# A gated cross-attention block with routed experts: normalisations moved from VectorE to GpSimd, and other positions in a written order

## The chip, the cores and the metric

The kernel runs on the 8 cores of one Trainium2 chip. Each core computes 2 of the 16 batch elements, 512 tokens, and holds all weights; the cores don't talk to each other. The metric is the device time of the slowest core, in microseconds.

## The reference

```
x = x + tanh(g_xattn) * attention(layernorm(x), ctx, ctx)     # 8 heads, each over 32 rows of one batch element
x = x + tanh(g_ffn) * ffn(layernorm(x))

attention(q, k, v):  qh = q.reshape(b*8, 32, 512); kh = k.reshape(b*8, 32, 512); vh = v.reshape(b*8, 32, 512)
    s = softmax(einsum('bdm,bdn->bmn', qh, kh) / sqrt(32), axis=-1);  einsum('bmn,bcn->bcm', s, vh)

ffn(x):  gate = x @ Wg + bg; the 6 largest of 8 gates, softmax over them, times the routed mask -> weight w of experts 0..5
    routed = sum_e w_e * ((silu(x @ Wgate_e + bgate_e) * (x @ Wup_e + bup_e)) @ Wdown_e + bdown_e)    # hidden 256
    shared = silu(x @ Ws_up + bs_up) @ Ws_down + bs_down                                              # hidden 512
    routed + shared

layernorm(x) = (x - mean) / sqrt(var + 1e-5)
```

Per core there are 16 heads (2 batch elements of 8), each with a 512x512 matrix of scores over the feature axis.

## The kernel before

The 512 tokens are 4 groups of 128 rows; a group is 4 heads of 32 rows. float32 products are made from rounded parts: a value is split in a high part (what the float32r format keeps) and a low part (the rest), and high x high, high x low and low x high are added.

For the scores of a head the three products are stacked along the contraction: `kst` holds K high, K high, K low (96 rows) and `qst` Q high, Q low, Q high. Per group ScalarE writes the high parts into `prep`, GpSimd the low parts, and SP's queue copies them into the stacks with 6 DMAs per head (`restack`). For group 0 the stacks are filled by engines and by DMAs from the same parts, head by head (the pieces `stack`); head 0 comes first. The two stacks and the two `prep` tiles alternate by group.

A head takes four chunks of 128 columns. `score` is one matmul per chunk; VectorE takes its row maximum (L672). `shift` puts the four maxima as a 97th row into the stack, so that the second matmul of the same product (`probT`) gives shifted, transposed scores; ScalarE takes the exponential (L561). GpSimd adds chunks 0 to 2 of a head (`presum`, L471 and L475). Per group there follow the sums of the denominators (`den`, two parts; part 1 needs the presums), four `value` pieces, `sums`, `denT` and `denB` (reciprocals, transposed and spread), `resid` (attention result into x; GpSimd adds for groups 0 to 2, VectorE for group 3), `stat2` (statistics on VectorE, the power -0.5 on GpSimd, L483), `scale2` (the second layer norm into `n2`, VectorE, L701), `norm2` (its transpose on TensorE) and `low2`. The first layer norm of a group is `stat1` and `prep` (VectorE, L659, into `qn`, for group 1 into `n2`).

After attention comes the feed-forward part: `upS`, `upG` and `upU` products, evaluation (`evS`, `evR`) and `down` products, all with weights that are split just before use (`split`: high part ScalarE, L591, low part GpSimd, L489). An `upS` piece has two halves; its half over groups 0 and 1 can run early and fills the gap in which the last groups are normalised.

The order is written out by hand. `plan()` builds one list of pieces; each engine walks this same list, takes its own part of each piece, and executes it strictly in order, with waits on semaphores between the engines. The list has a slot for each of the 64 score chunks and 30 more. Constants say in which slot a piece stands: `TAILS` (14 steps of each group, counted from the group's last exponentials), `VALS_AT`, `STAT_AT`, `PREP_AT`, `STACKS`, `SPLITS`, `UP_FILL` and so on. `FILLS` and `WARM` place matmuls on zeros that compute nothing, ahead of the first score (28) and between the pieces (14). SP has its own order: restacks by head, and weight loads ahead of a head that `SUP_LD`, `SMALL_LD` and `EXP_LD` give.

The orders that matter for the edits, before: a presum of a group's first head waits until the denominators two groups back are done (`wait(pool, pd_done, g)`); `prep` of group 2 and 3 waits until the previous use of `qn` is over; `scale2` waits for the previous `norm2`.

Of the kernel before, what the change touches and what calls it, by code (L numbers as in the profile page):

```python
# [29 lines left out]
HR = 32  # L30
# [27 lines left out]
TAILS = ((1, 0, 2, 2, 9, 12, 7, 9, 11, 12, 17, 19, 20, 21),  # L58
# [15 lines left out]
ROWS_AT = (4, 5)  # L74
SMALL_LD = 8
SUP_LD = 11
# [90 lines left out]
def build(nc, x, ctx_in, g_xattn, g_ffn, Wg, bg, Wgate, bgate, Wup, bup, Wdown, bdown,  # L167
# [8 lines left out]
    with ExitStack() as es:  # L176
# [91 lines left out]
        stk0 = [sem(f"stk0_{j}") for j in range(HG)]  # L268
        stk_dma = [sem(f"stk_dma{j}") for j in range(HG)]
# [17 lines left out]
        N_ENGINE = [5] + [3] * (HG - 1)  # L287
        N_DMA = [1] + [3] * (HG - 1)
# [38 lines left out]
        def _(sp):  # L327
# [20 lines left out]
            for j in range(HG):  # L348
                rows = slice(HR * j, HR * j + HR)
                sp.dma_start(kst[0][2 * HR:STACK, j, :].bitcast(F32), prep[0][rows, KL, :].bitcast(F32))\  # L350
                    .then_inc(stk_dma[j], 16)
                if j > 0:
                    sp.dma_start(kst[0][HR:2 * HR, j, :].bitcast(F32), prep[0][rows, KH, :].bitcast(F32))\
                        .then_inc(stk_dma[j], 16)
                    sp.wait_ge(qh_rdy, 1)
                    sp.dma_start(qst[0][2 * HR:STACK, j, :].bitcast(F32), prep[0][rows, QH, :].bitcast(F32))\
                        .then_inc(stk_dma[j], 16)
# [60 lines left out]
        def _(pool):  # L418
# [24 lines left out]
            ev = 0  # L443
            for piece in seq:
                kind = piece[0]
                if kind == "stat1":
# [4 lines left out]
                    if g > 0:  # L451

                        pool.wait_ge(kh_rdy, g + 1)
                        gp.tensor_tensor(to[:, KL, :], ct[:, g, :], to[:, KH, :].bitcast(F32), ALU.subtract)\
                            .then_inc(k_rdy, 1)
                elif kind == "prep":
                    g = piece[1]
                    to = prep[g % 2]
                    if g > 0:

                        pool.wait_ge(qh_rdy, g + 1)
                        gp.tensor_tensor(to[:, QL, :], normed(g)[:], to[:, QH, :].bitcast(F32), ALU.subtract).then_inc(q_rdy, 1)
                elif kind == "presum":
# [35 lines left out]
        def _(act):  # L499
            ev = 0  # L500
            for piece in seq:
                kind = piece[0]
                if kind == "stat1":
                    g = piece[1]
                    act.wait_ge(ld_c[g], 16)
                    if g == 2:
                        for j in range(HG):
# [9 lines left out]
                elif kind == "stack":  # L517
                    j = piece[1]
                    rows = slice(HR * j, HR * j + HR)
                    if j > 0:  # L520
                        nc.scalar.activation(kst[0][0:HR, j, :], ct[rows, 0, :], ACT.Copy).then_inc(stk0[j], 1)
                    act.wait_ge(qn_rdy, 1)
                    for q in ((0, 2) if j == 0 else (0,)):
                        nc.scalar.activation(qst[0][HR * q:HR * q + HR, j, :], qn[rows, :], ACT.Copy).then_inc(stk0[j], 1)
# [97 lines left out]
        def _(dve):  # L622
# [18 lines left out]
            for piece in seq:  # L641
                kind = piece[0]
                if kind == "stat1":
                    g = piece[1]
                    dve.wait_ge(ld_x[g], 16)
                    stats(xa[:, g, :], mv1, ve1, float(HR), ln1_mv)
                    if g == 0:

                        dve.wait_ge(kh_rdy, 1)
                        v.tensor_tensor(prep[0][:, KL, :], ct[:, 0, :], prep[0][:, KH, :].bitcast(F32), ALU.subtract)\  # L650
                            .then_inc(k0_rdy, 1)
                elif kind == "prep":
# [7 lines left out]
                elif kind == "stack":  # L660

                    j = piece[1]
                    rows = slice(HR * j, HR * j + HR)
                    dve.wait_ge(qh_rdy, 1)
                    v.tensor_tensor(qst[0][HR:2 * HR, j, :], qn[rows, :], prep[0][rows, QH, :].bitcast(F32), ALU.subtract)\
                        .then_inc(stk0[j], 1)
# [359 lines left out]
```

## Time and profile before

| | us |
|---|---|
| median of 3 runs | 241.5 (240.87 to 241.6) |
| profiled execution | 241.5 |
| its span on the slowest core (core 3) | 239.7 |
| spans of the 8 cores | 236.6 to 239.7 |
| busy: TensorE, VectorE, ScalarE, GpSimd | 221.1, 122.7, 110.1, 135.7 |

Attention and the second layer norm fill the first 111 us, the feed-forward part the rest. The page in 40 equal slices of 6 us:

```profile
PE   8969999998999919899999899999999999999994
DVE  2798786866768780454179154431441243134304
ACT  3687786874689724530554233332433233333100
POOL 4225767974669954700465858566656755665220
PEclk9996799999999985999999999999999999999999
```

Each digit is the busy share in tenths, in the last line the clock that TensorE was granted. PE is TensorE, DVE VectorE, ACT ScalarE, POOL GpSimd. A busy TensorE isn't TensorE at its peak: a matmul counts from its start to its modelled end.

### The profile page before, as it was taken

The page shows a single profiled execution, that of the slowest core. Times are in us where ns is not written, and L with a number is a line of the kernel's source. Part 1 is how long each engine was busy: PE and PEld are TensorE (multiplying, and loading weights), DVE is VectorE, ACT ScalarE, POOL GpSimd, SP SyncE. Part 2 cuts the span into 40 slices and gives each one's busy share as a digit, 9 for nine tenths or more (in the row PEclk, how much of TensorE's full clock was granted, in tenths as well). Part 3 has the DMA queues.
Part 4 walks back from the last instruction along what each step waited for, and adds up shares of the span by engine and source line. Part 5 has one row for each costly group of instructions (what it writes and reads, how often), then busy time and mean ns, then how long its engine had stood idle before and what let it go on. Part 6 is the DMA issues. An engine that isn't in the chain of part 4 may idle for free. (4 is left out here: it accounts for less than half of the span.)

```text
span 239.7 us, 3419 instructions; the slowest of 8 cores (236.6 to 239.7 us)
## 1 busy us (share of the span) xinstructions
PE 221.1 (92%) x1209; PEld 150.2 (63%) x1209; DVE 122.7 (51%) x207; ACT 110.1 (46%) x192; POOL 135.7 (57%) x124
## 2 busy tenths in 40 slices
PE   8969999998999919899999899999999999999994
PEld 2425544543553414358777688888888888888883
DVE  2798786866768780454179154431441243134304
ACT  3687786874689724530554233332433233333100
POOL 4225767974669954700465858566656755665220
PEclk9996799999999985999999999999999999999999
DMA  6366413475436000839997000000000000000004
GB/s 159 95 175 175 108 25 99 101 210 145 107 98 213 0 3 0 261 99 268 315 295 257 1 3 0 0 0 0 3 0 0 0 3 0 0 0 0 3 0 175
DMA packets 15624, 20.34 MB, mean 85 GB/s; under 512 B 2700, under 2 KB 8872, under 8 KB 15608
## 3 DMA queue, kind: packets, MB, share of 16 engines
q1 hardware_dynamic: 15608, 20.13, 28.9%
q8 instruction: 10, 0.16, 0.3%
q14 instruction: 6, 0.05, 0.1%
HBM read 13.68 MB, written 1.05 MB: 61 GB/s over the span
## 5 line engine op out<-in xcount | busy, mean ns | idle before, releaser
L672 DVE TENSOR_REDUCE negmax<-ps_s 128x1 fp32r<-128x512 f32 x64 | 42.2, 687 | 13.6 <-PE ps_s L849 13.0
L489 POOL TENSOR_TENSOR arena<-probs,arena 128x512 fp32r<-128x512 f32 x30 | 38.7, 1292 | 17.2 <-ACT arena L591 17.2
L591 ACT ACTIVATE arena<-probs 128x512 fp32r<-128x512 f32 x30 | 19.0, 634 | 55.6 <-PE ps_s L792 21.8
L561 ACT ACTIVATE probs<-ps_t 128x512 f32<-128x512 f32 x64 | 36.6, 595 | 16.6 <-PE ps_t L870 16.1
L849 PE MATMUL ps_s<-arena 96*128 96x512 f32 x64 | 32.2, 504 | 3.6 <-DVE negmax L672 2.2
L494 POOL TENSOR_TENSOR arena<-hv,arena 128x512 fp32r<-128x512 f32 x16 | 21.2, 1323 | 24.5 <-DVE arena L777 24.5
L471 POOL TENSOR_TENSOR sdn_raw<-probs 128x512 f32<-128x512 f32 x16 | 20.4, 1273 | 17.7 <-ACT probs L561 16.4
L870 PE MATMUL ps_t<-arena 97*128 97x512 f32 x64 | 28.3, 444 | 1.1 <-ACT arena L553 0.7
L849 PEld LDWEIGHTS ps_s<-arena 96*128 96x128 f32 x64 | 12.9, 202 | 18.1 <-issue 8.3
L790 PE MATMUL ps_t<-xt,arena 128*128 128x512 f32 (+1 forms) x64 | 23.6, 369 | 0.5 <-ACT hv L610 0.5
L790 PE MATMUL ps_s<-xt,arena 128*128 128x512 f32 (+1 forms) x64 | 23.4, 365 | 0.1
L791 PE MATMUL ps_s<-xt,arena 128*128 128x512 f32 (+1 forms) x64 | 23.2, 363 | 0.0
L792 PE MATMUL ps_t<-xt,arena 128*128 128x512 f32 (+1 forms) x64 | 23.2, 363 | 0.0
L791 PE MATMUL ps_t<-xt,arena 128*128 128x512 f32 (+1 forms) x64 | 23.2, 362 | 0.0
L792 PE MATMUL ps_s<-xt,arena 128*128 128x512 f32 (+1 forms) x64 | 23.2, 362 | 0.0
L475 POOL TENSOR_TENSOR sdn_raw<-sdn_raw,probs 128x512 f32<-128x512 f32 x16 | 20.5, 1278 | 1.3
L767 DVE SCALAR_TENSOR_TENSOR hv<-ps_s,bias,wb 128x512 f32<-128x512 f32 x6 | 4.5, 750 | 31.6 <-PE ps_s L792 31.6
L882 PE MATMUL ps_v<-probs,vt 128*32 128x512 f32 x128 | 18.1, 659 | 1.0 <-DVE rb L686 1.0
L870 PEld LDWEIGHTS ps_t<-arena 97*128 97x128 f32 x64 | 13.2, 207 | 6.8 <-ACT arena L553 2.7
L767 DVE SCALAR_TENSOR_TENSOR hv<-ps_t,bias,wb 128x512 f32<-128x512 f32 x6 | 4.5, 750 | 24.2 <-PE ps_t L792 24.2
L773 DVE SCALAR_TENSOR_TENSOR hv<-tn,hv 128x512 f32<-128x512 f32 x16 | 12.1, 754 | 7.2 <-ACT hv L610 6.7
L790 PEld LDWEIGHTS ps_t<-xt,arena 128*128 128x128 f32 x64 | 12.1, 188 | 2.9 <-issue 1.0
(158 smaller groups left out, 410.3 us busy)
## 6 DMA issues: line engine op xcount, KB each, us to landing
arena<-arena SPq DMA_DIRECT2D x82, 64.0 KB, 2.0
probs<-in_L_ffn_Wgate SPq DMA_DIRECT2D x5, 512.0 KB, 10.6
probs<-in_L_ffn_Wup SPq DMA_DIRECT2D x5, 512.0 KB, 11.6
probs<-in_L_ffn_Wdown SPq DMA_DIRECT2D x5, 512.0 KB, 12.0
xa<-in_x SPq DMA_DIRECT2D x4, 256.0 KB, 2.9
ct<-in_ctx SPq DMA_DIRECT2D x4, 256.0 KB, 4.3
sup_raw<-in_L_ffn_Ws_up SPq DMA_DIRECT2D x1, 1024.0 KB, 8.3
sdn_raw<-in_L_ffn_Ws_down SPq DMA_DIRECT2D x1, 1024.0 KB, 7.8
```

The costliest lines, as they stand in the source:

```text
L471: gp.tensor_tensor(presum[:, j, :], probs[:, g % 2, j, 0, :], probs[:, g % 2, j, 1, :], ALU.add)\
L475: gp.tensor_tensor(presum[:, j, :], presum[:, j, :], probs[:, g % 2, j, c, :], ALU.add)\
L489: gp.tensor_tensor(shaped(w_slot(u)[:, 1, :], src), src, shaped(w_slot(u)[:, 0, :], src).bitcast(F32), ALU.subtract).then_inc(wlo_rdy, 1)
L494: gp.tensor_tensor(h_slot(ev)[:, 1, :], hv[:, ev % 2, :], h_slot(ev)[:, 0, :].bitcast(F32), ALU.subtract).then_inc(lo_rdy, 1)
L561: nc.scalar.activation(probs[:, g % 2, h % HG, c, :], ps_t[c % 2][:], ACT.Exp).then_inc(t_free, 1)
L591: nc.scalar.activation(shaped(w_slot(u)[:, 0, :], src), src, ACT.Copy).then_inc(whi_rdy, 1)
L672: v.tensor_reduce(negmax[:, h % 2, c:c + 1], ps_s[c % 2][:], axis=AX.X, op=ALU.max, negate=True)\
L790: mm(dst, stat(0), mov(0), start=first, stop=False)
L791: mm(dst, stat(0), mov(1), start=False, stop=False)
L792: return mm(dst, stat(1), mov(0), start=False, stop=last)
L849: mm(ps_s[c % 2][:], qst[g % 2][0:STACK, j, c * P:(c + 1) * P], kst[g % 2][0:STACK, j, :], start=True, stop=True).then_inc(s_full, 1)
L870: mm(ps_t[c % 2][:], kst[g % 2][0:AUG, j, c * P:(c + 1) * P], qst[g % 2][0:AUG, j, :], start=True, stop=True).then_inc(t_full, 1)
```

## The change

All normalisations but the very first (`prep` of group 0) go from VectorE to GpSimd, under the same piece: `prep` of groups 1 to 3 and `scale2` of all four groups. Also moved from VectorE to GpSimd are the low parts of group 0's queries for heads 1 to 3 (`stack`); head 0's stays on VectorE. For head 0 the copy of K low into the stack is made by ScalarE instead of a DMA. And nearly all constants of the order are others: among them `TAILS`, with `scale2` of groups 0, 1, 2 in slots 41, 62, 82 of the list, `norm2` in 42, 70, 83 and `split` 5 in 81 (before: `scale2` in 42, 61 and 76, `split` 5 in 65).

```diff
-TAILS = ((1, 0, 2, 2, 9, 12, 7, 9, 11, 12, 17, 19, 20, 21),
-         (1, 0, 3, 6, 8, 12, 3, 3, 10, 14, 18, 22, 28, 28),
-         (1, 5, 3, 6, 11, 11, 5, 5, 13, 14, 19, 21, 23, 25),
-         (3, 0, 5, 0, 1, 7, 5, 9, 12, 17, 18, 19, 19, 22))
-VALS_AT = (2, 23, 35, 64)
-STAT_AT = (10, 26)
-PREP_AT = (1, 24, 31)
-STACKS = (32, 3, 5, 6)
-SMALL = 28
-BIAS = 53
-ZERO = 72
-DERIVE = 84
-SPLITS = (54, 54, 56, 57, 61, 65)
-UP_FILL = (85, 92, 84, 83)
-WARM = 28
-FILLS = (0, 0, 1, 3, 3, 5, 5, 6, 8, 11, 13, 15, 17, 24)
-ROWS_AT = (4, 5)
-SMALL_LD = 8
-SUP_LD = 11
+TAILS = ((2, 0, 2, 4, 4, 10, 4, 11, 12, 14, 16, 18, 19, 22),
+         (2, 2, 2, 4, 7, 13, 4, 11, 13, 14, 16, 23, 31, 32),
+         (1, 1, 3, 2, 5, 16, 7, 9, 10, 16, 16, 27, 28, 30),
+         (1, 1, 2, 6, 14, 17, 6, 11, 15, 17, 22, 22, 22, 22))
+VALS_AT = (0, 29, 55, 60)
+STAT_AT = (8, 28)
+PREP_AT = (0, 24, 34)
+STACKS = (31, 4, 6, 8)
+SMALL = 27
+BIAS = 51
+ZERO = 77
+DERIVE = 87
+SPLITS = (55, 56, 56, 58, 64, 81)
+UP_FILL = (88, 93, 89, 92)
+WARM = 35
+FILLS = (33, 4, 4, 3, 32, 30, 0, 11, 77, 28, 12, 6, 14, 21, 146, 149, 228, 215, 207, 205, 214, 199)
+ROWS_AT = (4, 4)
+SMALL_LD = 7
+SUP_LD = 4
...
             sp.wait_ge(k0_rdy, 1)
-            for j in range(HG):
+            for j in range(1, HG):
...
 # GpSimd
                 elif kind == "prep":
                     if g > 0:
-
+                        if g == 2:
+                            pool.wait_ge(stk0[HG - 1], N_ENGINE[HG - 1])
+                            pool.wait_ge(low_rdy, HG - 1)
+                        elif g == 3:
+                            pool.wait_ge(q_rdy, 2)
+                        pool.wait_ge(ln1_rs, g + 1)
+                        gp.tensor_scalar(normed(g)[:], xa[:, g, :], mv1[:, 0:1], rs1[:], ALU.subtract, ALU.mult)\
+                            .then_inc(qn_rdy, 1)
                         pool.wait_ge(qh_rdy, g + 1)
                         gp.tensor_tensor(to[:, QL, :], normed(g)[:], to[:, QH, :].bitcast(F32), ALU.subtract).then_inc(q_rdy, 1)
+                elif kind == "stack" and piece[1] > 0:
+                    j = piece[1]
+                    rows = slice(HR * j, HR * j + HR)
+                    pool.wait_ge(*before)
+                    pool.wait_ge(qh_rdy, 1)
+                    gp.tensor_tensor(qst[0][HR:2 * HR, j, :], qn[rows, :], prep[0][rows, QH, :].bitcast(F32), ALU.subtract)\
+                        .then_inc(low_rdy, 1)
+                    pool.wait_ge(low_rdy, j)
...
+                elif kind == "scale2":
+                    g = piece[1]
+                    pool.wait_ge(ln2_rs, g + 1)
+                    if g > 0:
+                        pool.wait_ge(m_full, misc[("norm2", g - 1)][0] + 1)
+                    else:
+                        pool.wait_ge(q_rdy, 1)
+                    gp.tensor_scalar(n2[:], xa[:, g, :], mv2[:, 0:1], rs2[:], ALU.subtract, ALU.mult).then_inc(n2_rdy, 1)
...
 # ScalarE
+                    if g == 0:
+                        act.wait_ge(k0_rdy, 1)
+                        nc.scalar.activation(kst[0][2 * HR:STACK, 0, :], prep[0][0:HR, KL, :].bitcast(F32), ACT.Copy)\
+                            .then_inc(stk0[0], 1)
                     act.wait_ge(qn_rdy, g + 1)
+                    if g == 0:
+                        for q in (0, 2):
+                            nc.scalar.activation(qst[0][HR * q:HR * q + HR, 0, :], qn[0:HR, :], ACT.Copy).then_inc(stk0[0], 1)
                     nc.scalar.activation(prep[g % 2][:, QH, :], normed(g)[:], ACT.Copy).then_inc(qh_rdy, 1)
...
 # VectorE
-                    if g == 2:
-                        dve.wait_ge(stk0[HG - 1], N_ENGINE[HG - 1])
-                    elif g == 3:
-                        dve.wait_ge(q_rdy, 2)
-                    dve.wait_ge(ln1_rs, g + 1)
-                    v.tensor_scalar(normed(g)[:], xa[:, g, :], mv1[:, 0:1], rs1[:], ALU.subtract, ALU.mult).then_inc(qn_rdy, 1)
+                elif kind == "prep" and piece[1] == 0:
+                    dve.wait_ge(kh_rdy, 1)
+                    v.tensor_tensor(prep[0][:, KL, :], ct[:, 0, :], prep[0][:, KH, :].bitcast(F32), ALU.subtract)\
+                        .then_inc(k0_rdy, 1)
+                    dve.wait_ge(ln1_rs, 1)
+                    v.tensor_scalar(qn[:], xa[:, 0, :], mv1[:, 0:1], rs1[:], ALU.subtract, ALU.mult).then_inc(qn_rdy, 1)
+                    dve.wait_ge(stk0[0], N_ENGINE[0] - 2)
+                    v.tensor_tensor(qst[0][HR:2 * HR, 0, :], qn[0:HR, :], qst[0][0:HR, 0, :].bitcast(F32), ALU.subtract)\
+                        .then_inc(stk0[0], 1)
...
-                elif kind == "scale2":
-                    g = piece[1]
-                    dve.wait_ge(ln2_rs, g + 1)
-                    if g > 0:
-                        dve.wait_ge(m_full, misc[("norm2", g - 1)][0] + 1)
-                    else:
-                        dve.wait_ge(q_rdy, 1)
-                    v.tensor_scalar(n2[:], xa[:, g, :], mv2[:, 0:1], rs2[:], ALU.subtract, ALU.mult).then_inc(n2_rdy, 1)
```

A fill position above 93 lies behind the list and places nothing, so there are 14 fillers in both kernels.

## Rows read from the trace of the kernel before

**Rows 1.** Windows, core 3: us, busy us (instructions) per engine, granted clock, DMA.
```profile
160.00:180.00 20.00, 20.00 (x90) 16.53 (x89) 7.16 (x12) 7.12 (x12) 12.29 (x10) 1.00 0.00 1
...
20.00:80.00 60.00, 57.48 (x369) 28.79 (x367) 43.36 (x79) 45.58 (x82) 45.03 (x39) 0.94 0.46 122
84.20:88.90 4.70, 0.00 (x0) 0.00 (x0) 4.62 (x3) 0.89 (x2) 3.14 (x3) 0.91 0.00 0
89.00:95.20 6.20, 6.20 (x27) 2.47 (x27) 0.00 (x0) 2.32 (x5) 2.50 (x2) 0.52 0.01 3
```
**Rows 2.** Timeline of VectorE: start us, us, instruction.
```profile
80.79 6.83 DVE L701 TENSOR_SCALAR n<-xa,mv,rs 128x512 f32<-128x512 f32 x1
```
**Rows 3.** Timeline of GpSimd beside it, first and last of six.
```profile
79.92 1.28 POOL L489 TENSOR_TENSOR arena<-sup_raw,arena 128x512 fp32r<-128x512 f32 x1
...
86.07 1.26 POOL L471 TENSOR_TENSOR sdn_raw<-probs 128x512 f32<-128x512 f32 x1
```
**Rows 4.** The normalisations by line, core 4 and core 3: min/median/max ns.
```profile
L701 DVE TENSOR_SCALAR n<-xa,mv,rs x4: 536/546/6883, 56.1 to 109.0; 128x512 f32<-128x512 f32 x4
...
L659 DVE TENSOR_SCALAR qn<-xa,mv,rs x3: 541/1352/1400, 6.5 to 43.0; 128x512 f32<-128x512 f32 x3
```
**Rows 5.** Timeline of TensorE around the last scores and the last norm.
```profile
82.13 0.40 PE L849 MATMUL ps_s<-arena 96*128 96x512 f32 x1
...
83.67 0.47 PE L870 MATMUL ps_t<-arena 97*128 97x512 f32 x1
88.97 0.58 PE L858 MATMUL ps_m<-ident_r,negmax 128*1 128x128 f32 x4 [4.82 <-DVE negmax L672]
...
98.08 2.78 PE L882 MATMUL ps_v<-probs,vt 128*32 128x512 f32 x24 [1.03 <-DVE rb L686]
...
106.20 0.38 PE L790 MATMUL ps_t<-xt,arena 128*128 128x256 f32 x1
...
110.50 0.28 PE L792 MATMUL ps_s<-xt,arena 128*128 128x256 f32 x1
...
111.09 0.63 PE L928 MATMUL ps_m<-ident,n 128*128 128x128 f32 x4 [0.31 <-DVE n L701]
```
**Rows 6.** Groups by line, 0 to 112 us: busy us, mean ns, idle before.
```profile
L561 ACT ACTIVATE probs<-ps_t 128x512 f32<-128x512 f32 x64 | 36.6, 595 | 16.6 <-PE ps_t L870 16.1
...
L475 POOL TENSOR_TENSOR sdn_raw<-sdn_raw,probs 128x512 f32<-128x512 f32 x16 | 20.5, 1278 | 1.3
...
L429 POOL MEMSET hv<- 1x512 f32 x1 | 0.5, 514 | 0.0
```
**Rows 7.** Timeline of TensorE: a den piece, the wait before denT 1.
```profile
57.13 1.06 PE L895 MATMUL ps_d<-sdn_raw,ones_v 128*32 128x512 f32 x8
59.00 0.63 PE L909 MATMUL ps_m<-ident,dsb 128*128 128x128 f32 x4 [0.81 <-ACT dsb L567]
```
**Rows 8.** Timeline: statistics on VectorE, zeroing on ScalarE.
```profile
99.33 0.69 DVE L635 BATCH_NORM_STATS2 st<-xa 128x6 f32<-128x512 f32 x1 [1.40 <-POOL xa L480]
...
98.09 0.64 ACT L532 ACTIVATE wst<-ident 128x512 fp32r<-128x512 f32 x1
```
**Rows 9.** Timeline of GpSimd: a first presum, a power.
```profile
58.37 1.27 POOL L471 TENSOR_TENSOR sdn_raw<-probs 128x512 f32<-128x512 f32 x1 [1.41 <-ACT probs L561]
...
109.81 0.55 POOL L483 TENSOR_TENSOR rs<-ve,mhalf 128x1 f32<-128x1 f32 x1 [8.69 <-DVE ve L638]
```
**Rows 10.** Timeline of TensorE at the start: warm turns, first scores.
```profile
1.19 8.66 PE L814 MATMUL ps_v<-still 128*128 128x512 bf16 x28 [1.19 <-DVE still L631]
...
9.93 0.59 PE L849 MATMUL ps_s<-arena 96*128 96x512 f32 x1
...
14.34 0.49 PE L849 MATMUL ps_s<-arena 96*128 96x512 f32 x1 [1.43 <-DVE arena L665]
```
**Rows 11.** SP: the 1 MB load; time to landing of the restack copies.
```profile
46.58 0.58 SPq L396 DMA_DIRECT2D sup_raw<-in_L_ffn_Ws_up  x1
...
DMA to landing us min/median/max: 2.0/2.0/6.9
```

More of the change, by code:

```diff
@@ L286, in build @@
         N_SMALL = 10
[L287 to L288 removed]
+        N_ENGINE = [6] + [2] * (HG - 1)
+        N_DMA = [0] + [3] * (HG - 1)
         def exp_raw(e):
@@ L351, in _ @@
                     .then_inc(stk_dma[j], 16)
[L352 to L357, printed above, removed]
+                sp.dma_start(kst[0][HR:2 * HR, j, :].bitcast(F32), prep[0][rows, KH, :].bitcast(F32))\
+                    .then_inc(stk_dma[j], 16)
+                sp.wait_ge(qh_rdy, 1)
+                sp.dma_start(qst[0][2 * HR:STACK, j, :].bitcast(F32), prep[0][rows, QH, :].bitcast(F32))\
+                    .then_inc(stk_dma[j], 16)
             def restack(g, j):
@@ L443, in _ @@
             ev = 0
+            before = (consts, 1)
             for piece in seq:
@@ L455, in _ @@
                             .then_inc(k_rdy, 1)
+                        before = (k_rdy, g)
                 elif kind == "prep":
@@ L459, in _ @@
                     if g > 0:
+                        if g == 2:
[6 more added lines that the diff above has]
+                            .then_inc(qn_rdy, 1)
                         pool.wait_ge(qh_rdy, g + 1)
                         gp.tensor_tensor(to[:, QL, :], normed(g)[:], to[:, QH, :].bitcast(F32), ALU.subtract).then_inc(q_rdy, 1)
+                        before = (q_rdy, g)
+                elif kind == "stack" and piece[1] > 0:
[6 more added lines that the diff above has]
+                    pool.wait_ge(low_rdy, j)
                 elif kind == "presum":
@@ L476, in _ @@
                             .then_inc(pre_done, 1)
+                    before = (pre_done, h * (NC - 2) + c)
                 elif kind == "resid" and piece[1] < G - 1:
@@ L506, in _ @@
                     if g == 2:
-                        for j in range(HG):
+                        for j in range(1, HG):
                             act.wait_ge(stk_dma[j], 16 * N_DMA[j])
@@ L520, in _ @@
                     if j > 0:
[L521 to L524, printed above, removed]
+                        for dst, src in ((kst, ct[rows, 0, :]), (qst, qn[rows, :])):
+                            nc.scalar.activation(dst[0][0:HR, j, :], src, ACT.Copy).then_inc(stk0[j], 1)
                 elif kind == "init":
@@ L645, in _ @@
                     dve.wait_ge(ld_x[g], 16)
+                    wait(dve, qn_rdy, g)
                     stats(xa[:, g, :], mv1, ve1, float(HR), ln1_mv)
[L647 to L652, printed above, removed]
-                    g = piece[1]
-                    if g == 2:
-                        dve.wait_ge(stk0[HG - 1], N_ENGINE[HG - 1])
-                    elif g == 3:
-                        dve.wait_ge(q_rdy, 2)
-                    dve.wait_ge(ln1_rs, g + 1)
-                    v.tensor_scalar(normed(g)[:], xa[:, g, :], mv1[:, 0:1], rs1[:], ALU.subtract, ALU.mult).then_inc(qn_rdy, 1)
[L660 to L666, printed above, removed]
+                elif kind == "prep" and piece[1] == 0:
[7 more added lines that the diff above has]
+                        .then_inc(stk0[0], 1)
                 elif kind == "score":
@@ L692, in _ @@
                     dve.wait_ge(x2_rdy, g + 1)
+                    wait(dve, n2_rdy, g)
                     stats(xa[:, g, :], mv2, ve2, 1.0, ln2_mv)
-                elif kind == "scale2":
-                    g = piece[1]
-                    dve.wait_ge(ln2_rs, g + 1)
-                    if g > 0:
-                        dve.wait_ge(m_full, misc[("norm2", g - 1)][0] + 1)
-                    else:
-                        dve.wait_ge(q_rdy, 1)
-                    v.tensor_scalar(n2[:], xa[:, g, :], mv2[:, 0:1], rs2[:], ALU.subtract, ALU.mult).then_inc(n2_rdy, 1)
                 elif kind == "low2":
@@ L844, in _ @@
                         pe.wait_ge(stk0[j], N_ENGINE[j])
-                        pe.wait_ge(stk_dma[j], 16 * N_DMA[j])
+                        wait(pe, low_rdy, j)
+                        wait(pe, stk_dma[j], 16 * N_DMA[j])
                     elif c == 0:
```

1 line of the change is left out of this document (added).

## The prediction

> **What bounds the kernel now.** I read the windows of the slowest core first. From 160 us on TensorE is busy for the whole of each 20 us window at full clock, and nothing there is edited; so this stage keeps its length. From 20 to 80 us TensorE is busy for 57.48 of 60 us [rows 1]. The reader should see that attention is already near TensorE's own length: at most 2.5 us of idle time can be won there. One stretch is different: from 84.20 to 88.90 TensorE does nothing, and from 89.00 to 95.20 it is busy all the time, but at a granted clock of 0.52, its lower level [rows 1].
>
> The cause stands in the timelines. VectorE's normalisation of group 1 for the second layer norm starts at 80.79 and takes 6.83 us, and only then come the row maxima that stand behind it [rows 2]. Meanwhile GpSimd runs six instructions back to back, from 79.92 until the last, started at 86.07, is over at 87.33 [rows 3]. The same form takes 0.54 us elsewhere, and core 4 shows the same maximum (6883 ns): this is no accident of one core. Two of VectorE's three normalisations into qn also took 1.35 to 1.40 instead of 0.54 [rows 4]. So a VectorE instruction of this form, one that reads and writes SBUF, is held while GpSimd is busy, and a backlog on GpSimd multiplies the hold.
>
> The Trainium skill, "SBUF — State Buffer", section "Who interferes with whom", says that such an instruction and GpSimd share a port pair and that whoever issues first has it for its whole instruction. By this rule VectorE would get the pair after one GpSimd instruction, and this stall would be worth about 1 us and not 6. The trace disagrees on that length: six went by [rows 2, 3]. The sums below use the measured length.
>
> **What the stall costs.** TensorE issues the last score at 82.13 and the last matmul before the gap at 83.67, and continues at 88.97 after 4.82 us of idle time, released by the row maximum [rows 5]. The change takes seven normalisations of VectorE away, this one too, so the gap goes: −4.8. The 6.2 us at half clock that follow it held work that takes about 3.1 at full clock: −3.1. The idle 1.03 at 98.08 follows from the same lateness: −1.0. All three lie on TensorE's queue, which is filled from there to the end.
>
> **What comes instead, after the last score.** Let T be its issue (82.13 before). The landmark at the other end is the transpose of the last group's second norm, at 111.09 [rows 5], 28.96 after T. All behind it keeps its order.
> - Behind T, eight exponentials are left, one by one on ScalarE at 0.595 each [rows 6], with a shift, a residual scale and a weight split (about 0.6 each) between: T+7.1. Before, value matmuls stood between them and filled the waits; now the probability matmuls stand in a row. TensorE issues the last of these at about T+6.3, then norm2 of group 1 (0.4), value (2,3), den (3,0), value (3,0), den (3,1), value (3,1) at 1.0 each (a piece is 8 records, 1.06, and the next may start 1.0 after it [rows 7]) and denT: T+12.3.
> - GpSimd needs some 1.24 us per instruction in a row [rows 3]. It waits at presum (12,1) for den (2,1), at T−4.1, then has ten operations of 1.24 and one normalisation: T+9.3. TensorE wants this at T+9.7: no wait, with 0.4 us to spare.
> - Then norm2 of group 2 waits. GpSimd: residual add to T+10.6; VectorE's statistics 0.69 and three small ones (1.2 in all [rows 8]) to T+11.8; the power 0.55 [rows 9] to T+12.4. Now split 5 stands ahead of the normalisation (position 81 against 82). Its first half is on ScalarE behind the sums (T+11.4) and the zeroing, which is two of 0.64 [rows 8] and a short one: ready at T+13.3. GpSimd's split ends at T+14.6, the normalisation at T+15.4. TensorE has been idle since T+12.3: +3.2.
> - Transpose, value (3,2), denB, value (3,3): T+19.2. Three half products cover 4.4 us, as from 106.20 to 110.50 and one matmul [rows 5]: T+23.6. Beside them runs the chain of the last residual (product and sum 0.69 each, statistics 1.2, power 0.55, with hand-overs 3.3, then the normalisation) ends at about T+23.3. Landmark: T+23.6. Against 28.96 that is −5.4.
>
> **GpSimd's price for one normalisation.** No row shows it. Below: a memset over 512 elements, 0.51; above: a two-input operation of 512, 1.28 [rows 6]. It has one input, and of arithmetic in GpSimd's rows only two-input operations have this size; I take 0.75. The Trainium skill, "GPSIMD Engine Reference", section "4.1 Engine selection", has one-input work at "roughly line-rate", which would be about VectorE's own price: the three places where it counts would give back some 0.6 us together.
>
> **What moves T.**
> - Work now ahead of T: value (2,2) (1.0) and vals 3 (0.36), less denT of group 2 (0.4): +1.0. Of the 14 fillers eight, not five, stand behind score 8: +0.4 (some lie in idle time).
> - A new wait at position 42. GpSimd's presum (8,1) waits for den (1,1), as it does now: the den at 57.13 ends at 58.19, GpSimd starts at 58.37 [rows 7, 9]. The normalisation of group 0 is now queued behind this presum on GpSimd, and norm2 of group 0 stands on TensorE two matmuls behind the den. So 0.2 + 1.27 + 0.75 + 0.15 less 0.7 of matmuls: +1.7. Queued behind TensorE's wait are the scores, so all wait.
> - Idle time gone: of the 2.5 between 20 and 80 us, 0.81 is the wait for the sums before denT 1 [rows 7], which now stands seven positions later than its ScalarE copy; I give VectorE's relief (5.3 us of instructions less, 1.65 of it held time) another 0.9: −1.7.
> - Start. 28 warm turns begin at 1.19, and the first score starts at 9.93 [rows 10]. Seven turns more at 0.215, one filler less: 11.2. The first score of head 1 starts at 14.34 [rows 10]; in the changed order GpSimd must do the power, a key residue (1.27), the normalisation, wait for ScalarE, do the query residue (1.27) and then the low part of head 1 (1.27): 16.1. Later heads pay less: their low parts follow at 1.27 each, and no longer lie between the maxima on VectorE. By head 4 I come out level, within 1.5 either way. Cost 0.
> - The 1 MB weight load now goes out ahead of head 4's restack. Where it goes out now (46.58), small copies behind it needed up to 6.9 us instead of 2.0 [rows 11]. Issued at about 16.3, head 4's copies would be in by about 24.5, its score comes at 26: 0, but with a margin of only 1.5.
>
> T: +1.0 +0.4 +1.7 −1.7 = +1.4. Total 1.4 − 5.4 = −4.0. The profiled execution took 241.5 (span 239.7, 1.8 around it), which is the median of the runs shown. **Forecast 237.5.** This chain and no mean over cases.
>
> **Rivals.**
> 1. *Clean gain, 233.5.* The new waits are small: norm2 of group 2 finds its input in time and position 42 costs 0.5. Then −4.8 −3.1 −1.0 −1.7, +1.4 moved work, +1.3 exponentials in a row: −7.9, 233.6. For it: VectorE's maxima lose all their neighbours. Against: the two orders on GpSimd are plain in the code.
> 2. *GpSimd's chain decides, slower, 243.* The normalisation costs like a two-input operation, 1.28, so each place with GpSimd's normalisation in front of TensorE (position 42, group 2, group 3, head 1) costs 0.5 more: +2.1. And TensorE, half idle behind T and then idle 3 to 4 us in front of norm2 of group 2, comes back at the lower clock, as after the gap at 84 to 89 [rows 1]: 6.2 us at 0.52 again, +3.1. −4.0 +2.1 +3.1 = +1.2: 242.7. It decides from a wait of about 4 us there on. Against it: 0.81 at 59.00 did no such thing [rows 7], but 3 to 4 is nearer to 4.8.
> 3. *No change, 241.* The clock alone falls in the tail (+3.1), or the restack of head 4 lands 3 us late behind the weight load: 240.6 to 241.
> 4. *The stall only moves.* Other VectorE copies from SBUF to SBUF stay (the derive step, the hidden copies). If derive now meets a busy GpSimd, a hold of one to three instructions, 1.3 to 3.8, comes back in the last group: 239 to 241. By my times GpSimd is idle there.
>
> **How the numbers follow.** Forecast case 0.50, rival 1 0.22, rival 2 0.12, rival 3 0.10, rival 4 0.06. A difference of 0.3% (0.7 us) is about what measurement can tell from none. Faster (below 240.8): all of the first two, half of rivals 3 and 4 with a little less of the forecast case: 0.78. Same: 0.10. Slower: 0.12. The forecast case alone spans 235.5 to 239.5; with the clean gain below and the no-change case above the range is 233.3 to 241.5.
>
> **What would show it.** No VectorE instruction above 2 us before 95 us, and no TensorE gap of over 4 us behind the last score: the stall is gone. GpSimd's mean for 128x512 tensor-scalar rows: 0.75, bounds 0.51 and 1.28. A TensorE idle of 1.3 to 2.2 in front of the first norm2 transpose, released by GpSimd. One of 2.5 to 4 in front of the third, also by GpSimd, with its split just before. First score at 11.2, head 1 at 16.1. Granted clock in the 10 us behind the last score: 1.0 for the forecast, near 0.5 for rival 2. The forecast is wrong if the last score comes later than 85 us, or if the distance from it to the last norm2 transpose isn't 22 to 25.5 us.

## The result and the profile after

The changed kernel takes 250.2 us (median; 249.03 to 252.35). The kernel before takes 241.55 on the same chip, so the ratio is 1.038, with a 95% interval of 1.029 to 1.047. Some runs of any kernel here fall in a slower state in which part of the cores has a lower clock (once the kernel before, at 257.09 us, once run 5, at 270.69, and those of run 2), and the ratios leave them out. The forecast was 237.5, range 233.3 to 241.5: the time is 8.7 us on the other side of no change. The spans of the eight cores are 246.1 to 248.4 us, so it is no matter of one core. All rows of after below are of core 2, the slowest.

The page of the changed kernel, 40 slices of 6.2 us, busy tenths, and the granted clock of TensorE in tenths:

```profile
PE   8949999998599998649798899999999999999994
...
POOL 4385778988545999762254866766476556664320
PEclk9985599999679999999999999999999999999999
```

The 1 of TensorE at 84 to 90 us in the page before has gone. Three dips stand in its place: 4 in the third slice (12 to 19 us; it was 6 before), 5 in the eleventh (62 to 68) and 6, 4 in the seventeenth and eighteenth (99 to 112). The clock falls behind the first two (5, 5 and 6, 7). VectorE is emptier than before, GpSimd fuller; it works 154.1 us now and not 135.7.

The normalisations on GpSimd by line: minimum, median and maximum in ns, first and last start in us, form:

```profile
L510 POOL TENSOR_SCALAR n<-xa,mv,rs x4: 2077/2078/2080, 62.4 to 117.2; 128x512 f32<-128x512 f32 x4
...
L468 POOL TENSOR_SCALAR qn<-xa,mv,rs x2: 2084/2084/2085, 37.5 to 50.4; 128x512 f32<-128x512 f32 x2
```

All of them take 2.08 us. This is the number that the prediction had as 0.75, with 1.28 for its upper bound [rows 6].

The timeline of TensorE: start, us, instruction, and in brackets the idle time ahead of it and what ended it. 91.40 is the last score (T), 119.37 the landmark, the norm2 transpose of group 3; before they are 82.13 and 111.09 [rows 5].

```profile
17.44 1.19 PE L865 MATMUL ps_s<-arena 96*128 96x512 f32 x2 [3.35 <-POOL arena L478]
...
64.58 1.09 PE L944 MATMUL ps_m<-ident,n 128*128 128x128 f32 x4 [2.98 <-POOL n L510]
...
91.40 0.45 PE L865 MATMUL ps_s<-arena 96*128 96x512 f32 x1
...
103.06 1.07 PE L911 MATMUL ps_d<-sdn_raw,ones_v 128*32 128x512 f32 x8 [0.69 <-POOL sdn_raw L493]
105.16 1.06 PE L898 MATMUL ps_v<-probs,vt 128*32 128x512 f32 x8 [1.04 <-ACT dsb L599]
109.98 0.63 PE L944 MATMUL ps_m<-ident,n 128*128 128x128 f32 x4 [3.17 <-POOL n L510]
119.37 0.63 PE L944 MATMUL ps_m<-ident,n 128*128 128x128 f32 x4 [1.54 <-POOL n L510]
```

Four long waits, each ended by a GpSimd instruction that the change put there, or by one queued behind it. The gap of 4.82 behind the last scores [rows 5] is nowhere.

The windows of the same core: us, busy us (instructions) for PE, PEld, DVE, ACT and POOL, then the granted clock, the DMA share and GB/s:

```profile
20.00:24.00 4.00, 3.90 (x12) 2.22 (x11) 3.50 (x9) 3.95 (x8) 1.25 (x3) 0.50 0.95 327
24.00:28.00 4.00, 4.00 (x11) 2.37 (x12) 2.38 (x4) 2.61 (x5) 3.20 (x4) 0.50 0.97 210
28.00:32.00 4.00, 4.00 (x20) 2.80 (x17) 2.91 (x5) 3.25 (x6) 2.77 (x3) 0.77 0.23 56
...
62.00:64.00 2.00, 0.00 (x0) 0.00 (x0) 0.09 (x1) 0.23 (x1) 2.00 (x2) 1.00 0.42 103
64.50:71.00 6.50, 6.42 (x23) 3.53 (x24) 2.38 (x4) 2.85 (x5) 1.92 (x2) 0.51 0.42 103
...
110.00:114.00 4.00, 4.00 (x58) 2.40 (x59) 2.61 (x7) 1.28 (x2) 0.00 (x0) 1.00 0.99 331
```

In 62 to 64 hardly anything but GpSimd works, and after it TensorE is busy for 6.42 us at its lower level. That work takes about half as long at the upper one: the clock costs 3.1 us here, as much as the wait that it follows. Behind the wait of 3.17, from 110 us on, it stays at 1.00 on this core. At the start the lower level was there before as well, but for less: 0.50 in 20 to 24 and 0.67 in 24 to 28 of the kernel before.

Where the 8.3 us at the landmark are: T comes 9.3 us later (forecast 1.4), and the way from T to the landmark takes 27.97 instead of 28.96 (forecast 23.6). Behind the landmark little changes: 129.0 us to the end of the span, 128.6 before.

### The profile page after: what moved, and what is told of

It reads as the page before. It is cut to its first block and busy times, and to the rows that moved or that the text cites. A ratio compares the mean times of both kernels' runs of the same rounds, so it can differ in the third digit from the quotient of the medians.

```text
span 248.4 us, 3442 instructions; the slowest of 8 cores (246.1 to 248.4 us)
## 1 busy us (share of the span) xinstructions
PE 225.5 (91%) x1213; PEld 153.5 (62%) x1216; DVE 109.1 (44%) x197; ACT 110.5 (44%) x193; POOL 154.1 (62%) x134
## 5 line engine op out<-in xcount | busy, mean ns | idle before, releaser
L865 PE MATMUL ps_s<-arena 96*128 96x512 f32 x64 | 34.2, 541 | 3.6 <-POOL arena L478 3.3
L886 PE MATMUL ps_t<-arena 97*128 97x512 f32 x64 | 30.1, 471 | 2.9 <-ACT arena L585 1.3
L489 POOL TENSOR_TENSOR sdn_raw<-probs 128x512 f32<-128x512 f32 x16 | 20.4, 1278 | 10.5 <-ACT probs L593 9.2
L865 PEld LDWEIGHTS ps_s<-arena 96*128 96x128 f32 x64 | 14.1, 222 | 17.3 <-issue 8.1
L806 PE MATMUL ps_s<-xt,arena 128*128 128x512 f32 (+1 forms) x64 | 23.2, 363 | 0.0
L806 PE MATMUL ps_t<-xt,arena 128*128 128x512 f32 (+1 forms) x64 | 23.2, 363 | 0.0
L807 PE MATMUL ps_t<-xt,arena 128*128 128x512 f32 (+1 forms) x64 | 23.2, 363 | 0.0
L807 PE MATMUL ps_s<-xt,arena 128*128 128x512 f32 (+1 forms) x64 | 23.2, 362 | 0.0
L886 PEld LDWEIGHTS ps_t<-arena 97*128 97x128 f32 x64 | 13.7, 215 | 10.4 <-ACT probs L593 5.1
L898 PE MATMUL ps_v<-probs,vt 128*32 128x512 f32 x128 | 17.6, 630 | 1.3 <-ACT dsb L599 1.0
L805 PEld LDWEIGHTS ps_s<-xt,arena 128*128 128x128 f32 x64 | 12.0, 188 | 3.1 <-issue 1.1
```

Source lines behind the costliest of these rows:

```text
L489: gp.tensor_tensor(presum[:, j, :], probs[:, g % 2, j, 0, :], probs[:, g % 2, j, 1, :], ALU.add)\
L805: mm(dst, stat(0), mov(0), start=first, stop=False)
L806: mm(dst, stat(0), mov(1), start=False, stop=False)
L807: return mm(dst, stat(1), mov(0), start=False, stop=last)
L865: mm(ps_s[c % 2][:], qst[g % 2][0:STACK, j, c * P:(c + 1) * P], kst[g % 2][0:STACK, j, :], start=True, stop=True).then_inc(s_full, 1)
L886: mm(ps_t[c % 2][:], kst[g % 2][0:AUG, j, c * P:(c + 1) * P], qst[g % 2][0:AUG, j, :], start=True, stop=True).then_inc(t_full, 1)
```

## The experiments

Two theories stood against each other. *A, engine:* the loss comes from the normalisations now on GpSimd, through their price in the orders of the queue. *B, positions:* it comes from the new constants (fillers, the earlier weight load, the moved pieces). A further question was what removed the gap of rows 5, and whether it has to be paid with a normalisation on GpSimd at all.

### 1. The new positions alone

The kernel before with all constants of the changed one; every normalisation stays on VectorE.

```
-TAILS = ((1, 0, 2, 2, 9, 12, 7, 9, 11, 12, 17, 19, 20, 21),
+TAILS = ((2, 0, 2, 4, 4, 10, 4, 11, 12, 14, 16, 18, 19, 22),
...
-FILLS = (0, 0, 1, 3, 3, 5, 5, 6, 8, 11, 13, 15, 17, 24)
+FILLS = (33, 4, 4, 3, 32, 30, 0, 11, 77, 28, 12, 6, 14, 21, 146, 149, 228, 215, 207, 205, 214, 199)
...
```

> The kernel before with all the new constants of the order, and every normalisation still on VectorE. Theory A (GpSimd's 2.08 us for a normalisation, behind its other work, is what costs, at norm2 of group 0, 2 and 3 and at head 1): the 2.98 us wait before norm2 of group 0 falls below 0.5, but the hold of VectorE's normalisation of group 1 behind a busy GpSimd is back (5 to 7 us); 243 to 246 us. Theory B (the positions are what costs, whichever engine normalises): 249 to 252 us.

Measured: 235.62 us, the kernel before 240.45 beside it; ratio 0.980 (0.977 to 0.983). Theory B is out: the positions gain 2.0%. The engine move on top of them costs 1.038 − 0.980 = 0.058, or 14.0 us of 241. TensorE no longer waits before norm2 of group 0 (57.50 below), as theory A has it; but its 243 to 246 us was missed, because the long hold of VectorE didn't come back.

So the gap of rows 5 is gone here too, with the normalisation of group 1 still on VectorE. VectorE's line by source, then the two timelines beside each other (core 6; start, us, instruction; the last three rows are TensorE's: norm2 of group 0, the last score and the landmark):

```profile
L701 DVE TENSOR_SCALAR n<-xa,mv,rs x4: 539/550/1266, 55.9 to 104.1; 128x512 f32<-128x512 f32 x4
```

```profile
82.13 1.27 DVE L701 TENSOR_SCALAR n<-xa,mv,rs 128x512 f32<-128x512 f32 x1
...
81.83 1.27 POOL L471 TENSOR_TENSOR sdn_raw<-probs 128x512 f32<-128x512 f32 x1
83.25 1.27 POOL L475 TENSOR_TENSOR sdn_raw<-sdn_raw,probs 128x512 f32<-128x512 f32 x1
...
57.50 0.60 PE L928 MATMUL ps_m<-ident,n 128*128 128x128 f32 x4
...
81.55 0.45 PE L849 MATMUL ps_s<-arena 96*128 96x512 f32 x1
...
104.79 0.63 PE L928 MATMUL ps_m<-ident,n 128*128 128x128 f32 x4
```

The instruction is held for 0.73 us and not for 6.3. GpSimd's 81.83 is over at 83.10, its next begins only at 83.25, and VectorE ends at 83.40, 0.30 behind the end of the first. In the kernel before, VectorE ended at 80.79 + 6.83 = 87.62, and the sixth instruction of GpSimd at 87.33 [rows 2, 3]: 0.29 apart. So VectorE gets in where GpSimd pauses, and the row of six had no pause. What gives the pause here is that the second presum adds to what the first has just written, and waits for it; in the row of six a split stands between the two, so that the first is long over.

### 2. The engines alone

The changed kernel with the constants of before.

> The changed kernel with the old constants: the normalisations on GpSimd at the old positions. Theory A: GpSimd does two presums and the normalisation behind the den of group 1 before norm2 of group 0, so TensorE waits 4 to 5 us there and comes back at the lower clock; 246 to 250 us. Theory B: the stall of VectorE is gone and nothing else is lost; 234 to 238 us.

Measured: 270.79 us, with a clock of 0.855 to 0.859 on cores 0 to 3. Cores 4 to 7 have 0.959 to 0.963, near the changed kernel's, and span 249.2 to 251.2 us; with the 1.8 around the span of before, that is 251 to 253, a little above the 246 to 250 of theory A. So the engine move alone costs some 11 to 12 us at the old positions, an estimate from four cores. The waits are the same in kind: TensorE, core 5:

```profile
16.78 0.77 PE L865 MATMUL ps_s<-arena 96*128 96x512 f32 x1 [4.12 <-POOL arena L478]
...
70.65 1.09 PE L944 MATMUL ps_m<-ident,n 128*128 128x128 f32 x4 [3.15 <-POOL n L510]
```

Head 1 waits 4.12 here and 3.35 in the changed kernel, and the first norm2 3.15 (4 to 5 were expected) and 2.98; a wait of 2.71 between them, at 50.17, stands behind a ScalarE instruction that had itself waited 3.42 for a normalisation on GpSimd (L468). So the engine move costs at either positions: net 11 to 12 us at the old ones, where it also takes the gap away, and 14.0 at the new ones, where there is no gap to take. The new positions do not cause the loss; whether they soften it isn't shown.

### 3. One normalisation on GpSimd

The kernel before, with only the normalisation of group 1, the one of the gap, on GpSimd.

```
+elif kind == "scale2" and piece[1] in (1,):          # GpSimd
...
+    gp.tensor_scalar(n2[:], xa[:, g, :], mv2[:, 0:1], rs2[:], ALU.subtract, ALU.mult).then_inc(n2_rdy, 1)
...
+wait(dve, n2_rdy, g)                                 # VectorE, statistics of the next group
```

> The kernel before with one instruction moved: the second norm of group 1, the one that was held 6.83 us, on GpSimd, same position. Theory A: TensorE's gap of 4.82 us and the slow stretch of 6.2 us behind it are gone, nothing new is waited for: 233 to 236 us. Rival (the gap was hidden by GpSimd's backlog, whose presums the last den waits for anyway, and they now come 2.08 later): 239 to 242 us.

Measured: 236.83 us, ratio 0.984 (0.980 to 0.989), just above the 233 to 236 of theory A. Net of what GpSimd's instruction costs, the gap and its lower clock are worth 3.8 us here, where the prediction had 8.9 gross. Something new is waited for: a den piece, for 1.69 to 1.76 us on all cores. On cores 6 and 7 the clock is 0.73 and 0.72 in 96 to 102, and they span 234.6 and 235.8 us; on the others it is 1.00, and they span 232.3 to 232.9. Core 7:

```profile
90.42 2.78 PE L891 MATMUL ps_v<-probs,vt 128*32 128x512 f32 x24 [1.03 <-DVE rb L694]
...
95.76 1.07 PE L904 MATMUL ps_d<-sdn_raw,ones_v 128*32 128x512 f32 x8 [1.70 <-POOL sdn_raw L475]
```

The first row is the wait of 1.03 that stood at 98.08 before [rows 5]: it is still there, though the gap is gone.

### 4. The price by itself

Behind the last store, so that nothing else runs, GpSimd does seven forms one after the other, each linked to the one before it, and then the same seven again. The time of the kernel as a whole says nothing here.

```
+pool.wait_ge(stored, G * 16)
...
+link(gp.tensor_scalar(x0, x1, mv1[:, 0:1], rs1[:], ALU.subtract, ALU.mult))
+link(gp.tensor_scalar(x0, x1, 0.5, 2.0, ALU.subtract, ALU.mult))
+link(gp.tensor_scalar(x0, x1, mv1[:, 0:1], None, ALU.subtract))
+link(gp.tensor_scalar(x0, x1, 0.5, None, ALU.mult))
+link(gp.tensor_scalar(x0[:, 0:256], x1[:, 0:256], mv1[:, 0:1], rs1[:], ALU.subtract, ALU.mult))
+link(gp.tensor_copy(x0, x1))
+link(gp.tensor_tensor(x0, x1, x2, ALU.subtract))
```

> The changed kernel with a row of GpSimd instructions behind its last store, twice, each waiting for the one before it: tensor_scalar of 128x512 with two scalars from SBUF (2.08 expected, as within the kernel), with two constants, with one scalar from SBUF, with one constant, half the columns, a copy, a two-input subtraction (1.27 expected). If the price is one of the two operations per element: one operation takes about 1.1 and constants or scalars make no difference. If it is one of fetching scalars: two constants take under 1.3. If contention in the kernel makes it: under 1.3 for all of them here. Its time is not compared.

Measured, timeline of GpSimd, core 4, in the order of the code (the second round is the same to 0.01):

```profile
248.62 2.07 POOL L527 TENSOR_SCALAR xa<-xa,mv,rs 128x512 f32<-128x512 f32 x1 [9.76 <-DMA out<-xa]
250.78 1.92 POOL L528 TENSOR_SCALAR xa<-xa 128x512 f32<-128x512 f32 x1
252.80 1.56 POOL L529 TENSOR_SCALAR xa<-xa,mv 128x512 f32<-128x512 f32 x1
254.46 1.49 POOL L530 TENSOR_SCALAR xa<-xa 128x512 f32<-128x512 f32 x1
256.05 1.23 POOL L531 TENSOR_SCALAR xa<-xa,mv,rs 128x256 f32<-128x256 f32 x1
257.34 0.61 POOL L532 COPY xa<-xa 128x512 f32<-128x512 f32 x1
258.04 1.26 POOL L533 TENSOR_TENSOR xa<-xa 128x512 f32<-128x512 f32 x1
```

Alone it takes 2.07, in the kernel 2.08: no contention is in this price. Reading the scalars from SBUF adds 0.15 to two constants (2.07 against 1.92), the second operation adds 0.43 to 0.51, and half the columns save 0.84; if the price is linear in the columns, about 0.39 of it is fixed. None of the readings put down beforehand fits as it stands: it is neither the scalars nor a fixed start, but mostly the operation itself, at more than the 1.1 expected for one. A copy is cheap at 0.61. As soon as there is arithmetic, one input costs more (1.49) than two inputs (1.26). That is why the row of a two-input operation [rows 6] was no upper bound.

### 5 and 6. The two halves of the engine move

Both with the new positions: in one the four normalisations of the second norm are on GpSimd (first norm as before), in the other the changed kernel has the second norm back on VectorE, so that the first norm's normalisations and the low parts stay on GpSimd.

```
-elif kind == "scale2":                                # 5: VectorE
...
-    v.tensor_scalar(n2[:], xa[:, g, :], mv2[:, 0:1], rs2[:], ALU.subtract, ALU.mult).then_inc(n2_rdy, 1)
+    gp.tensor_scalar(n2[:], xa[:, g, :], mv2[:, 0:1], rs2[:], ALU.subtract, ALU.mult).then_inc(n2_rdy, 1)
...
```

> New positions, the four second norms on GpSimd, the first norms and the low parts of group 0 on VectorE. Theory A (2.08 us at each place where TensorE waits for GpSimd's norm): over the 235.6 of the new positions alone come about 3 of wait before norm2 of group 0 and 2.5 to 3 for the lower clock behind it, 3 before norm2 of group 2, 1.5 before that of group 3: 244 to 246 us. Rival C (most of the loss is the start: head 1 waits for GpSimd): 237 to 240 us.

> The complement: new positions, the first norms and the low parts on GpSimd, the four second norms on VectorE. Theory A: only the start is later, by 2 to 3 us at head 1, and some is made up: 237 to 240 us. Rival C: 243 to 246 us. If the two parts add up, their losses over 235.6 sum to 14.6.

Measured: 249.14 us, ratio 1.031 (1.025 to 1.037), and 238.58 us, ratio 0.990 (0.987 to 0.993); the kernel before 240.78 beside them. The second is as expected; the first is above its 244 to 246. Against the positions alone (0.980) the second norm costs 0.051, or 12.3 us, and the first 0.010, or 2.5 us. Their sum, 0.062, is near the 0.058 of the whole. TensorE with the second norm alone on GpSimd, core 6, then its window behind the first of these waits:

```profile
61.14 1.09 PE L937 MATMUL ps_m<-ident,n 128*128 128x128 f32 x4 [2.99 <-POOL n L491]
...
107.02 0.63 PE L937 MATMUL ps_m<-ident,n 128*128 128x128 f32 x4 [3.17 <-POOL n L491]
...
117.72 0.63 PE L937 MATMUL ps_m<-ident,n 128*128 128x128 f32 x4 [1.17 <-POOL n L491]
```

```profile
64.00:68.00 4.00, 4.00 (x22) 2.17 (x18) 2.13 (x4) 1.78 (x4) 1.19 (x1) 0.57 0.44 106
```

The first two waits of the changed kernel come back to the hundredth or nearly (2.98, 3.17 and 1.54 there), though the start isn't touched: they belong to the order of GpSimd's queue and to the 2.08. The third is 1.17 here, as it is in the changed kernel on its five cores whose clock had fallen just before (1.16).

With the first norm alone on GpSimd head 1 waits (core 4):

```profile
17.41 1.19 PE L864 MATMUL ps_s<-arena 96*128 96x512 f32 x2 [2.87 <-POOL arena L478]
```

### 7. The first normalisation later

The changed kernel with norm2 of group 0 at position 46 in place of 42, and its low part (`low2`) at 47 in place of 45, so that GpSimd has time for the normalisation.

```
-TAILS = ((2, 0, 2, 4, 4, 10, 4, 11, 12, 14, 16, 18, 19, 22),
+TAILS = ((2, 0, 2, 4, 4, 10, 4, 11, 12, 14, 16, 18, 23, 24),
```

> The changed kernel with one edit: norm2 of group 0 four slots later (46 instead of 42) and its low part in 47. Theory A: TensorE has four scores' work ahead of it (some 5 us), the 2.98 us wait and the lower clock behind it go: 5 to 6 us faster than the changed kernel, 244 to 246 us. Rival (the time is owed to GpSimd, which is late for the next thing anyway): 249 to 251 us.

Measured: 245.92 us, ratio to the kernel before 1.021 (1.017 to 1.025), against 1.038: 4.0 us back, where 5 to 6 were expected. The wait of 2.98 is gone, and T comes at 85.1 instead of 91.4, 6.3 us earlier. But in the tail (core 2):

```profile
103.95 1.08 PE L944 MATMUL ps_m<-ident,n 128*128 128x128 f32 x4 [3.17 <-POOL n L510]
...
115.92 0.63 PE L944 MATMUL ps_m<-ident,n 128*128 128x128 f32 x4 [1.16 <-POOL n L510]
```

```profile
104.00:110.00 6.00, 6.00 (x52) 2.82 (x52) 2.40 (x6) 1.28 (x2) 0.00 (x0) 0.50 0.94 290
```

The same wait of 3.17 at norm2 of group 2 is now followed by 6 us at the lower level. On core 2 of the changed kernel it wasn't (1.00 in 110 to 114). The clock was low already from 92.7 to 97.0 (0.60), behind no wait above 0.71. So from T to the landmark there are 30.9 us instead of 28.0, and 2.9 of the 6.3 are given back: at the landmark, and in the span of the slowest core (248.4 to 245.0), 3.4 are left, against 4.0 by the ratios.

### 8. Pauses on GpSimd instead of another engine

The kernel before, its positions and engines as they were, with GpSimd waiting for its own result after each of the first six splits and each second presum. No wait is taken away and no work is moved.

```
+if u < len(W_RING):
+    pool.wait_ge(wlo_rdy, u + 1)
...
+pool.wait_ge(pre_done, h * (NC - 2) + c)
```

> The kernel before, all work where it was; GpSimd waits for its own last result after each of the first six splits and after each second presum, which leaves a pause of about 0.15 us between instructions that otherwise start back to back. Theory D (VectorE's normalisation gets in only in a pause of GpSimd, and one held by a row of instructions waits for all of them): the longest one falls from 6.83 to under 2 us, TensorE's gap of 4.8 us and the slow stretch behind it go, 234 to 237 us. Rival (it waits because GpSimd is busy so long, pause or not): it stays near 6 us, 241 to 243 us.

Measured: 234.52 us, ratio 0.973 (0.970 to 0.977), the fastest of all: 2.7% under the kernel before and 6% under the changed one, as theory D has it. The spans of the eight cores are 231.4 to 232.2. Core 2: VectorE's line by source; the timelines of VectorE and GpSimd; the windows in which the gap and the slow stretch were [rows 1]:

```profile
L704 DVE TENSOR_SCALAR n<-xa,mv,rs x4: 540/546/1257, 56.4 to 103.0; 128x512 f32<-128x512 f32 x4
```

```profile
79.55 1.26 DVE L704 TENSOR_SCALAR n<-xa,mv,rs 128x512 f32<-128x512 f32 x1
...
79.24 1.29 POOL L490 TENSOR_TENSOR arena<-sup_raw,arena 128x512 fp32r<-128x512 f32 x1
80.61 1.34 POOL L475 TENSOR_TENSOR sdn_raw<-sdn_raw,probs 128x512 f32<-128x512 f32 x1
```

```profile
78.00:84.00 6.00, 5.72 (x41) 3.27 (x45) 3.38 (x5) 4.62 (x9) 5.84 (x6) 1.00 0.01 3
84.00:90.00 6.00, 4.96 (x64) 2.43 (x60) 1.38 (x2) 5.68 (x12) 5.69 (x6) 1.00 0.52 125
```

The pause between 80.53 and 80.61 is 0.08 us long, and VectorE's instruction is over at 80.81: 1.26 us and not 6.83. TensorE works 4.96 of the 6 us from 84 to 90 instead of standing still, at full clock. GpSimd loses about 0.1 per pause and nobody waits for that. This shows that the length of this hold is set by how long GpSimd goes on without a pause. Two of TensorE's waits say what is left of the gain: the 1.03 of [rows 5] stays (1.04), and a den piece now waits 1.03 for a presum.

## Why the prediction was wrong, step by step

**The price of a GpSimd normalisation: the step that failed.** 0.75 was taken between 0.51 and 1.28, and it measures 2.08, beyond both ends. The upper bound came from an operation with two inputs of the same size, on the thought that one input can't cost more. Run 4 shows that it does. It is 1.33 us more at each place where TensorE waits for such an instruction. Four places make 5.3 of the 12.3 us by which the landmark comes later than forecast (+8.3 instead of −4.0). The rest is terms that the sum put at nothing or too low: the lower clock behind the wait at position 42 (3.1), the start beyond the price (1.9), the work in the tail (1.7); 0.3 is left.

**Start.** The first score was forecast at 11.2 and comes at 11.12. Head 1 was forecast at 16.1 and comes at 17.44: 1.34 later, the size of the price. "Level by head 4", within 1.5, was wrong: score 16 starts at 30.2 instead of 27.0 (3.2 later), as head 1 did (3.1). Nothing was caught up; the term that the sum had at 0 measures 3.2. With the same positions and the work on VectorE (run 1, core 6) score 16 starts at 27.4. The wait of 3.35 is followed by a granted clock of 0.50, 0.50 and 0.77 in the three windows from 20 to 32 us, where the kernel before has 0.50, 0.67 and 1.00. Run 6 holds part of this as a price, 2.5 us for the first norm and the low parts.

**Position 42.** The wait was forecast at 1.7 and is 2.98; 1.7 + 1.33 = 3.03. Place and releaser are right and the price alone was off. What was missing is what follows: 6.42 us at 0.51, so 3.1 more on the slowest core. Rival 2 had this term, but only from a wait of about 4 us on, and only in the tail. It comes behind one of 3. All eight cores wait there 2.98 to 3.00, and all show a clock of 0.50 to 0.86 in 65 to 70.

**T.** With start +3.2, wait +3.0, clock +3.1, moved work and fillers +1.4 and the idle time gone −1.7 (the last two as forecast, not measured apart), the sum is +9.0; measured is +9.3. Run 1, with the same pieces moved, has T at 81.55 on core 6. The changed kernel's 91.40 is 9.85 later, of which start (2.8), wait and clock make 8.9. On its other cores T lies between 87.94 and 90.71; it is earliest on core 7, where the clock fell least behind position 42 (0.86 in 65 to 70), and latest on core 2 (0.50).

**The tail.** Forecast 23.6, measured 27.97. The timeline of GpSimd there, core 2:

```profile
94.39 2.08 POOL L510 TENSOR_SCALAR n<-xa,mv,rs 128x512 f32<-128x512 f32 x1
...
102.96 1.27 POOL L499 TENSOR_TENSOR xa<-rb,xa 128x512 f32<-128x512 f32 x1
105.51 0.56 POOL L502 TENSOR_TENSOR rs<-ve,mhalf 128x1 f32<-128x1 f32 x1 [1.27 <-DVE ve L670]
106.52 1.26 POOL L516 TENSOR_TENSOR arena<-exp_raw,arena 128x512 fp32r<-128x512 f32 x1 [0.45 <-ACT arena L623]
107.76 2.08 POOL L510 TENSOR_SCALAR n<-xa,mv,rs 128x512 f32<-128x512 f32 x1
```

The order is as forecast: residual, power, split 5, then the normalisation. It is ready at 109.84, T+18.4, where T+15.4 stood; two normalisations at 1.33 more are 2.7 of these 3.0. But TensorE too comes there at T+15.4 instead of T+12.3: among others value (3,0) waits 0.30, den (3,1) 0.69 and value (3,1) 1.04, where the sum had no wait. So the wait itself, 3.17, is the forecast 3.2 by luck, with both of its ends 3 us later than put down. Then norm2 of group 3 waits 1.54, where the forecast had its chain covered by 0.3: 0.3 of cover less 1.33 of price gives 1.0 of this. 23.6 + 3.1 + 1.5 = 28.2, near the 27.97. The work was put too low as well, whichever engine normalises: with VectorE's normalisation (run 1) TensorE is through denT at T+14.5 on seven cores, 2.2 behind the forecast T+12.3. Their landmark comes at T+22.1 (T+23.2 on core 6, above, where the clock fell to 0.58 in 88 to 92). That this lies near the forecast 23.6 is luck: the sum has a wait of 3.2 before norm2 of group 2, and run 1 has none there. Against the 20.4 that the sum has without this wait, 22.1 is 1.7 more: the work that was put too low.

**The stall: cost nearly right, cause half right.** It was put at 4.8 + 3.1 + 1.0 = 8.9. It goes in every variant, and runs 3 and 8, which take it away almost alone, gain 3.8 and 6.4 us by their ratios. With the 1.03 that a den piece newly waits in run 8, that is 7.4, near 4.8 + 3.1. The 1.0 was wrong: the wait at 98.08 doesn't follow from the lateness, for it stays at 1.03 and 1.04 in runs 3 and 8. In the changed kernel the like of it is 0.30. But the sentence "the change takes it away, so the gap goes" named the wrong part of the change. The new positions remove it without any engine move (run 1), and a pause does too (run 8). The mechanism, VectorE held while GpSimd works, was right; what ends the hold is, in the three kernels looked at, GpSimd's first pause. The Trainium skill, "SBUF — State Buffer", section "Who interferes with whom", has the loser blocked for the holder's whole instruction, which gave an estimate of about 1 us. Runs 1 and 8 agree, with holds of 0.7 us where a pause follows; the kernel before doesn't, with six instructions gone by.

**The rivals.** Rival 2, GpSimd's chain decides, is what happened: slower, with the new waits and the clock named. Its 242.7 was too small for its price (1.28). With the measured 2.08 its own four places give 4 x 1.33 = 5.3, and the clock behind position 42 gives 3.1: −4.0 + 5.3 + 3.1 = +4.4. Of the other 4.3, 1.9 is the start and 1.7 the tail, as above; 0.7 is not accounted for. Rival 1 (233.5) is what the positions alone come near to (235.62), but it meant them with the engine move. Rival 4 played no part: no VectorE instruction is held for 2 us. Of rival 3 the lower clock in the tail came on five of the eight cores, but not on the slowest. The early weight load did no harm that the rows show.

**What stays open.** The clock fell behind the wait at position 42 on all eight cores. Behind the equally long one at norm2 of group 2 it fell on five (0.62 to 0.90 in 110 to 114) and not on three (1.00). The three are cores 2, 4 and 6, the very ones whose clock was lowest behind position 42 (0.50, 0.51 and 0.50 in 65 to 70; the others 0.63 to 0.86). Why is not shown. Whether a single pause, in the row of six alone, would do as much as the pauses of run 8, and whether the pauses add to the new positions, was not tried.

## What to carry to other kernels

Before moving an instruction to another engine, look for a row of that very form on that engine, or time it there alone; the number of inputs did not order the prices here, and a row of another operation was no bound. Then go through that engine's queue and add, at each place where TensorE waits for it, not only the wait but the lower clock behind it: here a wait of 3 us cost 6 on the slowest core. Sum up the work for the case without the move too: a run with the new order alone (run 1) told the two apart. When VectorE is held beside a long row on GpSimd, look first for a place where GpSimd can wait for its own result; here two such waits gained more than any other edit.

## What was not expected of the hardware

- GpSimd at 128x512, f32: normalisation by two scalars from SBUF 2.07 to 2.08 us, one operation with one constant 1.49, two tensors 1.26, copy 0.61. The Trainium skill, "GPSIMD Engine Reference", section "4.1 Engine selection", has one-input work at "roughly line-rate": the copy agrees with that, with 0.61 against VectorE's 0.54 for a normalisation; one-input arithmetic doesn't, at 1.49 to 2.07.
- A pause of 0.08 us on GpSimd was enough to let a held VectorE instruction through (run 8). In the three kernels where the ends can be compared, VectorE ends 0.28 to 0.30 us behind the end of the GpSimd instruction ahead of the pause.
- TensorE's clock fell to its lower level for up to some 6 us behind waits of about 3 us, and not behind each: behind 3.17 us it stayed at 1.00 on core 2 of the changed kernel and was 0.50 on core 2 of run 7. It also fell without such a wait, to 0.60 from 92.7 to 97.0 us on core 2 of run 7, where TensorE had been busy for 6.32 of the 7.7 us before.
